# Loading the queries and keys of the first attention in a hybrid layer on eight cores: place and size of the transfers changed

## The chip, the cores and the metric

The kernel runs on 8 cores of one Trainium2 chip, four to a die. Each core runs the same program on its own inputs and exchanges nothing with the others. The metric is the device time of the slowest core in microseconds. The engines of a core are TensorE (PE), VectorE (DVE), ScalarE (ACT), GpSimd (POOL) and SyncE (SP), which here only waits and issues DMA transfers.

## The reference

The reference is one layer on x of shape (2, 1024, 256), float32:

```python
x = x + attn_a(layernorm(x), wq, wk, wv, wo)      # 32 query heads, 8 kv heads, head width 8, rotary, causal
x = x + ffn(layernorm(x), w_gate_up, w_down)      # 1024 inner columns, silu(gate) * up
x = x + attn_b(layernorm(x), Wq, bq, ...)         # 16 heads of width 16, causal, biases
x = x + ffn(layernorm(x), w_gate_up, w_down)
```

The first attention, the part the change touches:

```python
q = rope((x @ wq).reshape(B, N, 32, 8)); k = rope((x @ wk).reshape(B, N, 8, 8)); v = (x @ wv).reshape(B, N, 8, 8)
k = repeat(k, 4, axis=2); v = repeat(v, 4, axis=2)
scores = einsum('bhqd,bhkd->bhqk', q, k) / sqrt(8)
weight = softmax(where(causal, scores, -inf))
out = einsum('bhqk,bhkd->bhqd', weight, v).reshape(B, N, D) @ wo
```

## The kernel before

Four cores share one batch entry. Each computes the whole first attention and the first feed-forward of its 1024 rows, and then only its own quarter of the queries in the second attention and the second feed-forward.

**Precision.** The queries and keys of the first attention are split into three bf16 parts each, 24 rows for a head of width 8. They are computed tile by tile, transposed on TensorE, and stored to the scratch tensor `scratch_a` in HBM. From there SyncE loads them into `QT` and `KT` with the parts repeated in the order that the products need: 48 rows for a head, in two copies on partitions 0 to 47 and 64 to 111. Three more rows of `QT` hold minus the row maxima, split the same way, which SyncE copies in from `mT`.

**Groups and steps.** The first attention runs over 8 groups of 4 query heads (one kv head each). The sequence is cut into two halves (chunks) of 512 queries. The softmax needs the row maxima ahead, so each group has two passes over the scores:
- 40 score units, pieces ("S", g, n), in `scores` (lines 1420, 1425, mask 1400): TensorE computes 128 to 512 columns of scores into one of three banks, and VectorE takes their maxima (line 1025). After the units of a chunk VectorE negates and splits the maxima, TensorE transposes them (piece "M", line 1476), ScalarE copies them to `mT` (line 746), and SyncE's `load_max` (line 530) puts them into `QT`.
- 12 steps: transposed scores, pieces ("T", g, n), in `scores_T` (line 1445), exponentials on ScalarE (line 753), causal masks on GpSimd for the 8 diagonal steps (line 643), and the product with V, pieces ("V", g, step), in `weigh` (line 1461). Steps 0 to 3 belong to the first half, 4 to 11 to the second.

**The order.** `attention_a_plan` writes out one order for all engines. The score units of group g+1 are spread over the steps of the group before, from step 9 of group g-1 to step 8 of group g. Steps 9, 10 and 11 carry only four, three and one of the narrow first units. The max piece ("M", g+1, 0) stands in step 3 of group g, and ("M", g+1, 1) in step 11 of group g. So the first score unit of group 5, for one, stands in step 9 of group 3. It waits for that group's load on one of three semaphores, `A_LOADED[g % 3]`; `QT` has three slots in turn, `KT` one for each group.

**SyncE's queue.** SyncE works through one list in order, with a wait ahead of most entries. In round g it waits for ("M", g, 0) and issues its two max rows; then the load of group g+1; then a piece of the feed-forward weights (`load_weights`, line 545, rounds 0 to 5), for which GpSimd must have split the one before; then the max rows of ("M", g, 1) and a second weight piece. GpSimd splits weight piece 2g-1 behind its mask of step 0 of group g and piece 2g behind that of step 3, lines 631 and 633. A load is 24 transfers: for each half of the sequence and each of the two copies, three of queries (line 516: 48, 32 and 16 KB) and three of keys (line 520: 24, 16 and 8 KB), the latter read with a broadcast.

Of the kernel before, what the change touches and what calls it, by code (L numbers as in the profile page):

```python
# [27 lines left out]
CHUNKS = TILES // CHUNK  # L28
NT = CHUNK * P
# [9 lines left out]
HG = 4  # L39
# [4 lines left out]
DA, HEADS_A, KV_A = 8, 32, 8  # L44
GROUPS_A = HEADS_A // HG
NQ_A, NQK_A, NV_A = HEADS_A * DA, (HEADS_A + KV_A) * DA, KV_A * DA
ROW_A = PARTS * DA
BLOCKS_A = -(-(HEADS_A + KV_A) * ROW_A // P)
MAX_ROW = 48
ROWS_A = 64  # L50
Q_RUNS_A = [(0, 3, 0), (0, 2, 3 * DA), (0, 1, 5 * DA)]
K_RUNS_A = [(0, 3, 0), (1, 2, 3 * DA), (2, 1, 5 * DA)]
LOADS_A = 2 * (len(Q_RUNS_A) + len(K_RUNS_A))
# [213 lines left out]
def wait(eng, sem, value):  # L267

    if value > 0:
        eng.wait_ge(sem, value)  # L270


def hybrid_layer(nc, x_in, w_qkv_a_in, w_out_a_in, w_qkv_b_in, b_qkv_b_in, w_out_b_in, b_out_b_in,
# [5 lines left out]
    with ExitStack() as ctx:  # L279
# [88 lines left out]
        with ExitStack() as att_a_ctx:  # L368
# [4 lines left out]
            KT = att_a_sb("KT", [P, KV_A, SEQ], BF16)  # L373
# [106 lines left out]
        @block.sync  # L480
        def _(sp):
            for c in range(CHUNKS):
                sp.dma_start(x[:, c * CHUNK:(c + 1) * CHUNK, :],
                             x_rows[:, c * CHUNK:(c + 1) * CHUNK, :]).then_inc(s_x[c], 16)
            sp.dma_start(select[:, :], select_in).then_inc(s_in.own_rows, 16)
            sp.dma_start(mask_rows[:, :], mask_rows_in).then_inc(s_in.own_masks, 16)
            sp.dma_start(mask_cols_f[:, :], mask_cols_in).then_inc(s_in.own_masks, 16)
            sp.dma_start(w_out_a[:, :, :], w_out_a_in.rearrange("(k p) n -> p k n", p=P)).then_inc(s_in.wo_a, 16)
            sp.dma_start(w_qkv_b[:, :, :], w_qkv_b_in.rearrange("(k p) n -> p k n", p=P)).then_inc(s_in.wb, 16)
            sp.dma_start(w_out_b[:, :, :], w_out_b_in.rearrange("(k p) n -> p k n", p=P)).then_inc(s_in.wb, 16)  # L490
            sp.dma_start(bias_v[:, :], b_qkv_b_in[2 * DIM:3 * DIM].partition_broadcast(P)).then_inc(s_in.bias, 16)
            sp.dma_start(bias_out[:, :], b_out_b_in.partition_broadcast(P)).then_inc(s_in.bias, 16)

            def attention_a(s, q):

                rows = scratch_a.rearrange("(b p) t -> p b t", p=P)

                def store(tiles):
                    for u in range(*tiles, 2):
                        wait(sp, q.pt_copied, u + 2)  # L500
                        sp.dma_start(rows[:, :, u * P:(u + 2) * P],
                                     parts_T[:, :, u * P:(u + 2) * P]).then_inc(q.stored, 16)
                    wait(sp, q.stored, 16 * tiles[1] // 2)

                def load(g, chunks):

                    wait(sp, s.st_ready, 2 * STEPS * (g - 2))
                    src = scratch_a[g * HG * ROW_A:(g + 1) * HG * ROW_A, :].rearrange("(a b r) t -> r b a t", a=2, b=2)
                    head = (HEADS_A + g) * ROW_A
                    for c in chunks:  # L510
                        done = aa.early if g + c == 0 else A_LOADED[g % 3]
                        t = slice(c * NT, (c + 1) * NT)
                        for b in range(2):
                            for part, n, row in Q_RUNS_A:
                                row += b * ROWS_A
                                sp.dma_start(QT[row:row + n * DA, g % 3, c, :, :],  # L516
                                             src[part * DA:(part + n) * DA, b, :, t]).then_inc(done, 16)
                            for part, n, row in K_RUNS_A:
                                row += b * ROWS_A
                                sp.dma_start(KT[row:row + n * DA, g, t],  # L520
                                             scratch_a[head + part * DA:head + (part + 1) * DA, t].unsqueeze(0)
                                             .broadcast_to([n, DA, NT])).then_inc(done, 16)

                def load_max(g, c):

                    sp.wait_ge(s.mT_copied, CHUNKS * g + c + 1)
                    n = PARTS * HG // 2 * CHUNK
                    for b in range(2):
                        row = b * ROWS_A + MAX_ROW
                        sp.dma_start(QT[row:row + PARTS, g % 3, c, :, :].rearrange("r a t -> r (a t)"),  # L530
                                     mT[b * n:(b + 1) * n, :]).then_inc(s.m_loaded, 16)

                def load_weights(n):

                    wait(sp, s_in.split_low, n)
                    col = n * NT
                    if col < 2 * KC * INTER:
                        k, col = divmod(col, 2 * INTER)
                        src = w_gate_up_in[k * P:(k + 1) * P, col:col + NT]
                        dst = w_piece[:, :]  # L540
                    else:
                        m = (col - 2 * KC * INTER) // DIM
                        src = w_down_in[m * P:(m + 2) * P, :].rearrange("(m p) n -> p m n", p=P)
                        dst = w_piece[:, :].rearrange("p (m n) -> p m n", m=2)
                    sp.dma_start(dst, src).then_inc(s_in.w_piece, 16)


                store((0, CHUNK))
                sp.wait_ge(s_in.pad, 2)
                load(0, [0])  # L550
                store((CHUNK, TILES))
                load(0, [1])
                for g in range(GROUPS_A):
                    load_max(g, 0)
                    if g < GROUPS_A - 1:
                        load(g + 1, range(CHUNKS))
                    if g < W_GROUPS:
                        load_weights(W_EACH * g)
                    load_max(g, 1)
                    if g < W_GROUPS:  # L560
                        load_weights(W_EACH * g + 1)
                    if g == 1:
                        sp.dma_start(bias_cols[:, :, :].rearrange("p s f -> p (s f)"),
                                     b_qkv_b_in[0:2 * DIM].rearrange("(f p) -> p f", p=P),
                                     allow_slow_non_contiguous=True).then_inc(s_in.bias, 16)

            attention_a(aa, qa)
            for t in range(OWN_TILES):

                wait(sp, FFN[1].x_added, t + 1)  # L570
                sp.dma_start(out_rows[:, t, :], x_own[:, t, :]).then_inc(s_out.stored, 16)
            sp.wait_ge(s_out.stored, 16 * OWN_TILES)
# [749 lines left out]
        def _(pe):  # L1322
# [55 lines left out]
            def attention_a(s, q):  # L1378
# [27 lines left out]
                def scores(g, n):  # L1406
# [3 lines left out]
                        wait(pe, A_LOADED[0], 16 * LOADS_A)  # L1410
                    if g > 0 and n == 0:

                        wait(pe, A_LOADED[g % 3], 16 * LOADS_A * (CHUNKS * (g // 3 + 1) - (g % 3 == 0)))
                    bank = turn("S", g, n)
                    rows = slice(heads[0] % 2 * ROWS_A, heads[0] % 2 * ROWS_A + MAX_ROW)
                    diagonal = k0 + w == (i + 1) * P
# [426 lines left out]
```

## Time and profile before

| | us |
|---|---|
| median of 3 runs | 567.09 (564.38 to 570.78) |
| the profiled execution | 563.13 |
| its span on the slowest core, core 3 | 561.4 |
| spans of the 8 cores | 547.4 to 561.4 |
| busy on core 3: TensorE | 458.3 (82%) |
| VectorE | 340.1 (61%) |
| ScalarE | 266.6 (47%) |
| GpSimd | 80.0 (14%) |
| DMA queue of SyncE, packets | 16848, 13.35 MB |

The page and the views that follow are of core 3 of one profiled execution, where nothing else is said. A busy time says how long an engine had an instruction in work; a time in brackets behind a row is how long its engine had been idle before it and what ended that. PEclk is the clock granted to TensorE as a share of full speed: 1.00 is 2.4 GHz, 0.50 is 1.2 GHz, and a value between is the mean over a stretch that had both. SPq is SyncE's queue: its rows are the issues of transfers, not the transfers.

### The profile page before, as it was taken

How to read it: one execution, taken by the hardware profiler on the slowest of the kernel's cores; microseconds unless marked ns; L12 is line 12 of the kernel's file. 1: busy time of each engine (PE TensorE's matmuls, PEld its weight loads, DVE VectorE, ACT ScalarE, POOL GpSimd, SP SyncE). 2: the span in 40 equal slices, each digit the busy share in tenths (PEclk: the TensorE clock that was granted, in tenths of full speed). 3: DMA queues.
4: the chain of work that ended last, by engine and by line, in shares of the span. 5: the costliest groups of instructions: out<-in, count | busy, mean ns of one | idle time of the engine just before them, and what ended most of it. 6: DMA issues, size and time to landing. Idle time of an engine off the chain costs nothing.

```text
span 561.4 us, 9511 instructions; the slowest of 8 cores (547.4 to 561.4 us)
## 1 busy us (share of the span) xinstructions
PE 458.3 (82%) x3556; PEld 259.0 (46%) x3556; DVE 340.1 (61%) x812; ACT 266.6 (47%) x421; POOL 80.0 (14%) x123
## 2 busy tenths in 40 slices
PE   0764879699499695995969988998998998789788
PEld 0443333233143332332323322587986886455477
DVE  3675868668379395884865951546344467676333
ACT  2571323356357273572753687535054434356432
POOL 9100020022031140311401220120000000000000
PEclk9985565769799798997986999999998999699769
DMA  6133110102101011010110000000000000000000
GB/s 190 51 88 104 43 42 8 37 1 56 28 21 51 13 46 38 20 44 22 36 45 4 2 2 2 2 0 0 1 1 0 2 1 0 0 3 1 1 1 20
DMA packets 18206, 14.42 MB, mean 26 GB/s; under 512 B 4720, under 2 KB 16752, under 8 KB 18160
## 3 DMA queue, kind: packets, MB, share of 16 engines
q1 hardware_dynamic: 16848, 13.35, 8.4%
q8 instruction: 29, 0.48, 0.3%
q10 hardware_dynamic: 1312, 0.46, 0.3%
q14 instruction: 17, 0.14, 0.1%
HBM read 11.24 MB, written 2.36 MB: 24 GB/s over the span
## 4 chain that ended last, share of the span: by engine, by line
PE 47%; DVE 19%; SPq 16%; DMA 6%; issue 6%; ACT 5%; POOL 0%; ACTq 0%; DVEq 0%; POOLq 0%
PE PS L1547 15%; DVE mx L1025 11%; SPq L520 9%; PE PS L1461 8%; SPq L516 6%; PE PS L1420 4%; PE PS L1445 3%; DMA KT<-scratch_a 2%; PE PS L1400 2%; DMA w_qkv_a<-in_w_qkv_a 2%; PE PS L1620 2%; PE PS L1513 1%; DMA scratch_a<-attn_mem 1%; PE PS L1716 1%; PE PS L1696 1%
## 5 line engine op out<-in xcount | busy, mean ns | idle before, releaser
L1025 DVE TENSOR_REDUCE mx<-PS 128x1 f32<-128x512 f32 (+3 forms) x320 | 185.7, 631 | 84.5 <-PE PS L1400 72.3
L753 ACT ACTIVATE work<-PS 128x1024 f32<-128x1024 f32 (+1 forms) x192 | 147.4, 816 | 136.0 <-PE PS L1445 135.2
L1420 PE MATMUL PS<-KT,QT 48*128 48x512 bf16 (+3 forms) x320 | 93.7, 365 | 6.8 <-DMA KT<-scratch_a 3.1
L1461 PE MATMUL PS<-work,V 128*32 128x512 f32 (+3 forms) x768 | 93.8, 565 | 0.5 <-POOL work L643 0.3
L1445 PE MATMUL PS<-QT,KT 51*128 51x512 bf16 (+3 forms) x384 | 87.4, 358 | 4.7 <-ACT work L753 3.4
L643 POOL TENSOR_SCALAR_AFFINE_SELECT work<-work 128x512 f32<-128x512 f32 x64 | 40.3, 634 | 280.4 <-ACT work L753 280.4
L1425 PE MATMUL PS<-KT,QT 48*128 48x128 bf16 x256 | 46.5, 256 | 40.2 <-DMA KT<-scratch_a 39.0
L1420 PEld LDWEIGHTS PS<-KT,QT 48*128 48x128 bf16 x320 | 25.8, 98 | 87.6 <-DVE mx L1025 62.4
L1400 PE MATMUL PS<-mask_tri,mask_pick 64*128 64x128 bf16 (+1 forms) x384 | 61.4, 278 | 0.0
L1425 PEld LDWEIGHTS PS<-KT,QT 48*128 48x128 bf16 x256 | 21.9, 109 | 52.8 <-DMA KT<-scratch_a 37.2
L1547 PE MATMUL PS<-xnT_high,w_high 128*128 128x512 f32 (+1 forms) x96 | 36.0, 375 | 0.8 <-DVE xnT_low L976 0.5
L1119 DVE TENSOR_TENSOR h_sb<-gate_sb,PS 128x512 f32<-128x512 f32 (+1 forms) x24 | 14.3, 598 | 34.6 <-ACT gate_sb L784 34.6
L1547 PE MATMUL PS<-xnT_low,w_high 128*128 128x512 f32 (+1 forms) x96 | 35.1, 365 | 0.0
L1400 PEld LDWEIGHTS PS<-mask_tri,mask_pick 64*128 64x128 bf16 x384 | 32.3, 115 | 5.9 <-issue 1.4
L1547 PE MATMUL PS<-xnT_high,w_low 128*128 128x512 f32 (+1 forms) x96 | 35.0, 365 | 0.0
L784 ACT ACTIVATE gate_sb<-PS 128x512 f32<-128x512 f32 (+1 forms) x24 | 12.7, 528 | 46.7 <-PE PS L1547 46.7
L1445 PEld LDWEIGHTS PS<-QT,KT 51*128 51x128 bf16 x384 | 26.4, 99 | 17.9 <-ACT work L753 10.5
L835 ACT ACTIVATE PT_B<-PS 128x1024 f32<-128x1024 f32 (+3 forms) x32 | 22.0, 706 | 20.3 <-PE PS L1696 20.2
L1461 PEld LDWEIGHTS PS<-work,V 128*32 128x32 f32 x768 | 15.9, 113 | 20.9 <-issue 12.6
L1191 DVE CUSTOM_DVE_ANT_0 masked<-PS,mask_rows 128x512 bf16<-128x512 f32 x32 | 20.6, 688 | 7.3 <-PE PS L1666 7.3
L1547 PE MATMUL PS<-w_high,h_high 128*128 128x256 f32 x80 | 22.9, 286 | 0.0
L1547 PE MATMUL PS<-w_low,h_high 128*128 128x256 f32 x80 | 22.6, 283 | 0.0
(165 smaller groups left out, 649.5 us busy)
## 6 DMA issues: line engine op xcount, KB each, us to landing
scratch_a<-attn_mem SPq DMA_DIRECT2D x4, 512.0 KB, 3.3
w_piece<-in_w_gate_up SPq DMA_DIRECT2D x8, 256.0 KB, 2.6
QT<-scratch_a SPq DMA_DIRECT2D x32, 48.0 KB
x<-in_x SPq DMA_DIRECT2D x2, 512.0 KB, 8.2
QT<-scratch_a SPq DMA_DIRECT2D x32, 32.0 KB
w_piece<-in_w_down SPq DMA_DIRECT2D x4, 256.0 KB, 2.8
w_qkv_b<-in_w_qkv_b SPq DMA_DIRECT2D x1, 768.0 KB, 6.9
KT<-scratch_a SPq DMA_DIRECT2D x32, 24.0 KB
```

The source lines that it names most:

```text
L516: sp.dma_start(QT[row:row + n * DA, g % 3, c, :, :], src[part * DA:(part + n) * DA, b, :, t]).then_inc(done, 16)
L520: sp.dma_start(KT[row:row + n * DA, g, t], scratch_a[head + part * DA:head + (part + 1) * DA, t].unsqueeze(0) .broadcast_to([n, DA, NT])). ...
L643: nc.gpsimd.affine_select(out=t, in_=t, compare_op=ALU.is_ge, fill=0.0, base=0, pattern=[[0, HG], [1, P]], channel_multiplier=-1).then_inc ...
L753: nc.scalar.activation(PT[:, step % 3, 2 * half:2 * half + 2, off:NT], PS[:, 2 * half:2 * half + 2, off:NT], ACT.Exp, scale=SCALE_A).then_ ...
L835: nc.scalar.activation(dst[:, :, off:OWN], src[:, :, off:OWN], ACT.Exp, scale=SCALE_B).then_inc(s.exp_done, 1)
L1025: nc.vector.tensor_reduce(mx[:, c + half if c else 0, at:at + len(heads), i % CHUNK], PS[:, bank, 0:len(heads) * w].rearrange("p (h k) -> ...
L1400: last = nc.tensor.matmul(PS[:, bank, 0:n * w].rearrange("p (x k) -> p x k", k=w)[:, :, w - P:w], mask_pick[rows, half, :], mask_tri[rows, ...
L1420: last = nc.tensor.matmul(PS[:, bank, x0 * w:x0 * w + before], QT[rows, g % 3, i // CHUNK, h // 2, i % CHUNK * P:(i % CHUNK + 1) * P], KT[ ...
L1425: nc.tensor.matmul(PS[:, bank, x0 * w + before:(x0 + 1) * w], QT[rows, g % 3, i // CHUNK, h // 2, i % CHUNK * P:(i % CHUNK + 1) * P], KT[r ...
L1445: last = nc.tensor.matmul(PS[:, h, off:NT], KT[rows, g, j * P:(j + 1) * P], QT[rows, g % 3, c, half, off:NT], start=True, stop=True)
L1461: last = nc.tensor.matmul(PS[32 * h:32 * (h + 1), 6, off:NT], V[:, j, g, :], PT[:, step % 3, h, off:NT], start=(j == 0), stop=(j == 4 * c ...
L1547: mm = nc.tensor.matmul(dst, w[a], xs[b], start=start and a + b == 0, stop=stop and a == 1)
```

## The change

`load` handles a range of chunks in one transfer each instead of one transfer for each chunk, and takes the semaphore as an argument. Group 0 keeps its two loads of half a sequence each. Group 1 is loaded whole behind the first max rows of round 0. All later groups are loaded in round g as group g+2, behind the second max rows of that round and ahead of its second weight piece. The semaphore count that the score units wait for follows the smaller number of transfers.

```diff
-                def load(g, chunks):
+                def load(g, done, first, end):
 
                     wait(sp, s.st_ready, 2 * STEPS * (g - 2))
-                    src = scratch_a[g * HG * ROW_A:(g + 1) * HG * ROW_A, :].rearrange("(a b r) t -> r b a t", a=2, b=2)
+                    t = slice(first * NT, end * NT)
+                    src = scratch_a[g * HG * ROW_A:(g + 1) * HG * ROW_A, t].rearrange("(a b r) (c t) -> r b c a t", a=2, b=2, t=NT)
                     head = (HEADS_A + g) * ROW_A
-                    for c in chunks:
-                        done = aa.early if g + c == 0 else A_LOADED[g % 3]
-                        t = slice(c * NT, (c + 1) * NT)
-                        for b in range(2):
-                            for part, n, row in Q_RUNS_A:
-                                row += b * ROWS_A
-                                sp.dma_start(QT[row:row + n * DA, g % 3, c, :, :],
-                                             src[part * DA:(part + n) * DA, b, :, t]).then_inc(done, 16)
-                            for part, n, row in K_RUNS_A:
-                                row += b * ROWS_A
-                                sp.dma_start(KT[row:row + n * DA, g, t],
-                                             scratch_a[head + part * DA:head + (part + 1) * DA, t].unsqueeze(0)
-                                             .broadcast_to([n, DA, NT])).then_inc(done, 16)
+                    for b in range(2):
+                        for part, n, row in Q_RUNS_A:
+                            row += b * ROWS_A
+                            sp.dma_start(QT[row:row + n * DA, g % 3, first:end, :, :],
+                                         src[part * DA:(part + n) * DA, b, :, :, :]).then_inc(done, 16)
+                        for part, n, row in K_RUNS_A:
+                            row += b * ROWS_A
+                            sp.dma_start(KT[row:row + n * DA, g, t],
+                                         scratch_a[head + part * DA:head + (part + 1) * DA, t].unsqueeze(0)
+                                         .broadcast_to([n, DA, (end - first) * NT])).then_inc(done, 16)
...
                 store((0, CHUNK))
                 sp.wait_ge(s_in.pad, 2)
-                load(0, [0])
+                load(0, aa.early, 0, 1)
                 store((CHUNK, TILES))
-                load(0, [1])
+                load(0, A_LOADED[0], 1, CHUNKS)
                 for g in range(GROUPS_A):
                     load_max(g, 0)
-                    if g < GROUPS_A - 1:
-                        load(g + 1, range(CHUNKS))
+                    if g == 0:
+                        load(1, A_LOADED[1], 0, CHUNKS)
                     if g < W_GROUPS:
                         load_weights(W_EACH * g)
                     load_max(g, 1)
+                    if g + 2 < GROUPS_A:
+                        load(g + 2, A_LOADED[(g + 2) % 3], 0, CHUNKS)
                     if g < W_GROUPS:
                         load_weights(W_EACH * g + 1)
...
-                        wait(pe, A_LOADED[g % 3], 16 * LOADS_A * (CHUNKS * (g // 3 + 1) - (g % 3 == 0)))
+                        wait(pe, A_LOADED[g % 3], 16 * LOADS_A * (g // 3 + 1))
```

## Rows read from the trace of the kernel before

**Rows 1.** Cores: span and mean granted clock.
```profile
core 3: 561.4 us, clock 0.869
...
core 7: 558.5 us, clock 0.881
```

**Rows 2.** The page's part 4: the chain that ended last, by line.
```profile
PE PS L1547 15%; DVE mx L1025 11%; SPq L520 9%; PE PS L1461 8%; SPq L516 6%; PE PS L1420 4%; PE PS L1445 3%; DMA KT<-scratch_a 2%; PE PS L1400 2%; DMA w_qkv_a<-in_w_qkv_a 2%; PE PS L1620 2%; PE PS L1513 1%; DMA scratch_a<-attn_mem 1%; PE PS L1716 1%; PE PS L1696 1%
```

**Rows 3.** TensorE's waits (total, times, longest): two of core 3, then one of core 7.
```profile
PE PS L1425 <- DMA KT<-scratch_a: 39.0, 7, 7.6
...
PE PS L1476 <- DVE neg_m L1055: 4.2, 2, 2.3
...
PE PS L1425 <- DMA KT<-scratch_a: 40.0, 7, 7.5
```

**Rows 4.** Timeline of TensorE (start, us, line, operation): first scores, two V blocks.
```profile
45.78 0.41 PE L1425 MATMUL PS<-KT,QT 48*128 48x128 bf16 x4 [3.56 <-DMA KT<-scratch_a]
...
151.44 0.39 PE L1425 MATMUL PS<-KT,QT 48*128 48x128 bf16 x2 [7.59 <-DMA KT<-scratch_a]
...
187.44 0.39 PE L1425 MATMUL PS<-KT,QT 48*128 48x128 bf16 x2 [5.95 <-DMA KT<-scratch_a]
...
188.59 1.93 PE L1461 MATMUL PS<-work,V 128*32 128x512 f32 x8
...
192.77 1.07 PE L1461 MATMUL PS<-work,V 128*32 128x512 f32 x8
...
223.53 0.39 PE L1425 MATMUL PS<-KT,QT 48*128 48x128 bf16 x2 [5.77 <-DMA KT<-scratch_a]
```

**Rows 5.** Timeline of SyncE's queue, 201 to 222 us.
```profile
201.03 1.51 SPq L530 DMA_DIRECT2D QT<-mT  x2
206.79 0.36 SPq L545 DMA_DIRECT2D w_piece<-in_w_gate_up  x1
207.20 1.46 SPq L530 DMA_DIRECT2D QT<-mT  x2
208.71 1.42 SPq L516 DMA_DIRECT2D QT<-scratch_a  x3
...
220.30 1.92 SPq L520 DMA_DIRECT2D KT<-scratch_a  x3
```

**Rows 6.** Timeline of GpSimd: the splits of weight pieces 5 and 6.
```profile
198.63 0.61 POOL L631 CAST w_high<-w_piece 128x512 fp32r<-128x512 f32 x1
...
205.50 1.27 POOL L633 TENSOR_TENSOR w_low<-w_piece,w_high 128x512 fp32r<-128x512 f32 x1
```

**Rows 7.** Windows: us, then busy us of each engine, PEclk, DMA share, GB/s.
```profile
76.50:94.00 17.50, 15.83 (x106) 6.82 (x106) 13.15 (x30) 6.96 (x8) 0.00 (x0) 0.50 0.05 17
...
195.30:204.40 9.10, 8.31 (x87) 3.36 (x89) 7.97 (x17) 5.79 (x11) 4.32 (x7) 1.00 0.09 32
204.40:217.80 13.40, 12.99 (x122) 5.11 (x118) 12.34 (x23) 10.44 (x12) 2.82 (x4) 1.00 0.18 51
```

**Rows 8.** The same view: from a group's first score to the second max copy.
```profile
111.71:121.42 9.71, 9.71 (x69) 3.92 (x70) 4.36 (x12) 2.63 (x6) 1.90 (x3) 0.53 0.01 2
...
187.44:195.32 7.88, 7.88 (x69) 3.56 (x70) 4.27 (x12) 2.64 (x6) 1.42 (x3) 0.67 0.00 0
223.53:230.93 7.40, 7.12 (x69) 2.99 (x70) 4.09 (x12) 2.56 (x6) 1.42 (x3) 0.79 0.00 0
...
sum 50.27, PE 49.69 PEld 21.04 DVE 25.38 ACT 15.59 POOL 9.48; mean PE 8.28 PEld 3.51 DVE 4.23 ACT 2.60 POOL 1.58
```

**Rows 9.** Chain of waits: single issues, the 48 KB and the 16 KB query transfer.
```profile
212.18 0.41 SPq L516
...
213.09 0.44 SPq L516
```

**Rows 10.** Timeline of VectorE: the last maxima before group 4's wait.
```profile
181.34 1.29 DVE L1025 TENSOR_REDUCE mx<-PS 128x1 f32<-128x512 f32 x2 [0.23 <-PE PS L1400]
```

**Rows 11.** All issues of line 516: duration ns min/median/max.
```profile
L516 SPq DMA_DIRECT2D QT<-scratch_a x96: 317/415/1462, 37.5 to 291.8; - x96
```

## The prediction, made before the changed kernel was run

> **What bounds the kernel now.** I read the cores first: the slowest is core 3, with core 7 close behind [rows 1]. Its chain of waits gives SyncE's two load lines, L520 and L516, 9% and 6% of the span, together as much as the feed-forward matmuls, the line with the largest share [rows 2]. An engine that computes nothing stands on the path. The table of waits says who feels it: TensorE's first key matmul of a group, L1425, waits 39.0 us for KT in 7 waits, and no other wait inside the attention is above 4.2 us [rows 3]. TensorE's timeline splits the 39.0 [rows 4]: 3.56 us stand before group 0's first score, group 1 does not wait, and the other six waits, together 39.0 - 3.56 = 35.4 us, stand before the first scores of groups 2 to 7; group 3's is 7.59, group 4's 5.95, group 5's 5.77, which is the pattern of the rest.
>
> SyncE's timeline shows why, for group 5 [rows 5]. The issues stand in program order: max rows (3,1) at 201.03, weight piece 7 at 206.79, which waits for GpSimd's split of piece 6 (it ends at 205.50 + 1.27 [rows 6]), max rows (4,0) at 207.20, and only then, from 208.71, the 24 transfers of group 5. They take 208.71 to 220.30 + 1.92 = 222.22, 13.5 us at 0.56 us each, and TensorE resumes at 223.53. It was ready at 223.53 - 5.77 = 217.76. So the load is late because it starts late and because 24 issues take 13.5 us; its bytes are no limit, the DMA engines being 0.18 busy in that stretch [rows 7].
>
> The wait costs twice. In the stretch from the first score of the next group to the copy of the second max (steps 9 to 11 of a group, few score units) the mean granted clock is 0.53 for group 2, 0.67 for group 4, 0.79 for group 5: of the two levels, part at 1.2 GHz and part at 2.4; the following stretches of 9.1 and 13.4 us run at 1.00 [rows 7, 8]. What TensorE did before the fall was to sit in the wait.
>
> **The change, part by part.** (a) *Place.* The load of group g+2 goes into round g, right behind the second max rows, and no longer behind the next weight piece and the next round's first max rows. For group 5 that is 201.03 + 1.51 = 202.54 instead of 208.71, 6.2 us earlier; the name "two groups ahead" promises more than it is, because the old place was late in the same period. Its wait for the scores of group g-1 is over by then: those are consumed before weight piece 2g is issued. The order is the same for the groups around it.
>
> (b) *Number.* Groups 1 to 7 issue 12 transfers instead of 24. No row shows one of double length. Low end: the cost is per transfer, 12 x 0.56 = 6.7 us. High end: it follows the size, 13.5 us as before. I take the low end: the query transfer of 48 KB took 0.41 us, the one of 16 KB 0.44 [rows 9]. The last landing is some 1.3 us behind the last issue (222.22 to 223.53), I allow 2. So group 5 is there at 202.54 + 6.7 + 2 = 211.2, 6.5 us ahead of its need at 217.76. At the high end it is 218.0, 0.3 us late; with doubled bytes in the last transfer I allow 0.7 late in each of six groups, 4 us.
>
> (c) *What is queued behind.* Weight piece 7 now waits behind 12 issues and leaves at about 209.3 instead of 206.79 (216.1 at the high end). GpSimd needs it at the start of the next group, as it took piece 5 at 198.63 [rows 6], so one period later, at 227 with the 28.5 us forecast below. The slack is above 8 us; cost nothing, and if that cover went, GpSimd would hold the causal masks up by the lateness. Max rows (4,0) follow; their matmuls come one period after those of (3,0), at about 195.32 + 28.5 = 223.8 [rows 8]. Max rows (3,1) keep their place ahead of the load. Group 1's load loses half its issues and shortens no wait of TensorE: nothing.
>
> (d) *The wait.* It goes in full if nothing is late behind it. VectorE ended its backlog at 181.34 + 1.29 = 182.63, 1.1 us after TensorE stopped at 181.49 [rows 4, 10], and had nothing left to do in the wait. Gain 35.4 us. Next late is VectorE: 12.34 of 13.4 us busy in the last dense stretch [rows 7].
>
> (e) *The clock.* The six stretches sum to 50.27 us [rows 8]. Length times mean clock is what one would take if all of it scaled with a full clock: 9.71 x 0.53 = 5.15 for group 2, 7.40 x 0.79 = 5.85 for group 5. A V block of 8 matmuls shows that work here does scale, 1.93 us against 1.07 [rows 4]. VectorE sets a floor: 4.09 to 4.36 busy plus its 1.1 of backlog, 5.4. I take 6.0 for each, with the ends 5.4 and 7.4 (the shortest of the rows). Gain 50.3 - 36.0 = 14.3 us (17.9 to 5.9).
>
> Sum for core 3: 561.4 - 35.4 - 14.3 = 511.7. A period is then 6.0 + 9.1 + 13.4 = 28.5 us instead of the 36.1 between two of the waits' ends, 187.44 and 223.53. Core 7 waits 40.0 us on the same line [rows 3] from a span of 558.5; by the same sum it ends close to 512 as well, so the slowest core is at about 512. The profiled execution took 563.13 for its span of 561.4, 1.7 more: 513.5. That execution stands 0.7% below the median of the runs, 567.09, and I keep the ratio: **517 us**. Own range: with the low end of (e) 509.8 unscaled, with 7.4 there and 4 us of lateness 525.9, scaled 530.
>
> **The rivals.** *1: the wait goes, the clock credit does not.* The light steps might run at a mixed clock for another reason. For: from 76.5 to 94.0 the clock is 0.50 with no load waited for [rows 7]. Against: in all later groups it falls only around the wait. Only 35.4 us are gained: 561.4 - 35.4 + 1.7 = 527.7, scaled 531. Chance 0.09.
>
> *2: the long transfers cost more than double.* The queries' source now steps through part row, chunk and head. The wait returns from (217.76 - 2 - 202.54) / 12 = 1.10 us an issue; at 1.46, the longest single query issue in the trace [rows 11], group 5 lands at 222.1, 4.3 late, and the gain is 1.6 x 6 = 10 us and little clock: about 550 to 557. Against: the median of the 96 is 0.415 us, and the block of three that opens group 5 took 1.42 [rows 5]. Chance 0.04.
>
> *3: slower.* With the pauses gone the clock falls to 1.2 GHz inside the dense stretches and stays there, because TensorE keeps making short stops at its three score banks. TensorE is busy 8.31 + 12.99 = 21.3 us in them at 2.4 GHz; by the V blocks' 1.93 / 1.07 = 1.8 that becomes 38.3, with 9.7 for the light stretch a period of 48.0, 19.5 over the forecast. The 49.7 us gained are used up from 2.5 of the six groups; with all six, 513.5 + 117 = 630, scaled 635. For it speaks 76.5 to 94.0, TensorE 15.83 of 17.5 us busy at 0.50 throughout. Against it, the same ring of banks runs at 1.00 in 9.1 and 13.4 us of the later groups [rows 7]. Chance 0.03.
> Beside this rival stands a rule of the Trainium skill, "TensorE: Matmul & The Clock Gate", section "A second HAM failure mode: psum-queue depth-cycling": cycling through PSUM banks leaves many small idles between matmul groups, and from these alone the clock can oscillate. By that rule part of rival 3's price would be paid, without any long wait; the rows agree for group 0 and disagree for the groups after.
>
> *4: no change,* the loads being hidden on the cores that set the end. The waits of 39.0 and 40.0 us on cores 3 and 7 speak against it. Chance 0.02.
>
> **How the numbers follow.** The forecast has 0.82. The range 507 to 531 takes in the forecast's unknowns and rival 1, which leaves out rivals 2 to 4 and a tail, under 0.15. About 1% is what can be told from no change here, 561.4 to 572.8: slower is rival 3 and a nameless wait, 0.04; same is rival 4 and the edge of rival 2, 0.03; faster 0.93.
>
> **What the changed profile would show.** L1425 waiting for KT only for group 0, about 4 us (step d); 24 + 7 x 12 = 108 query and key issues instead of 192, at about 0.56 us (b; near 1.1 the high end); each block of 12 right behind the second max rows (a); max copies of the same kind 28 to 29 us apart; granted clock 1.00 from group 2 to group 6, and the core's mean above 0.9 (e); VectorE's share of the attention near 0.9; weight pieces landing ahead of GpSimd (c). It would be wrong if a wait of another name stood at steps 9 to 11, or if periods stayed above 30 us with the KT wait gone.

## The result, and the profile after

The changed kernel takes 520.89 us in the median of 4 runs (513.61 to 524.45), the kernel before 567.12 beside it. The ratio is 0.910, with a 95% interval of 0.898 to 0.922; it leaves out the two of the 4 runs (522.72 and 524.45 us) in which cores were slowed by a lower clock. On another chip the same pair gave 0.919 (0.914 to 0.925). The forecast was 517 us, or 0.912.

In the profiled execution of the changed kernel, which took 522.72 us, core 4 is the slowest, by a low clock in the last stages (shown in the next section but one). So its core 3 is read here beside core 3 of before [rows 1]. First the cores, with span and mean granted clock:

```profile
core 3: 510.9 us, clock 0.922
core 4: 520.9 us, clock 0.898
```

Core 3 went from 561.4 to 510.9 us; the sum had said 511.7. How much of that agreement is chance, the section on the prediction says. The page's chain of the slowest core, by line, answers [rows 2]:

```profile
PE PS L1547 16%; DVE mx L1025 16%; PE PS L1461 11%; PE PS L1420 6%; PE PS L1445 4%; PE PS L1400 2%; DMA w_qkv_a<-in_w_qkv_a 2%; PE PS L1469 2%; PE PS L1620 2%; PE PS L1716 2%; DMA scratch_a<-attn_mem 2%; PE PS L1650 2%; PE PS L1513 2%; PE PS L1696 2%; PE PS L1425 2%
```

Both load lines of SyncE are gone from it. The maxima on VectorE (L1025) rose from 11% to 16%, and the V products (L1461) from 8% to 11%. TensorE's waits on core 3 (total, times, longest), beside [rows 3]:

```profile
PE PS L1331 <- DMA w_qkv_a<-in_w_qkv_a: 12.3, 1, 12.3
PE PS L1420 <- DMA KT<-scratch_a: 4.3, 1, 4.3
...
PE PS L1420 <- DVE mx L1025: 4.1, 16, 0.4
PE PS L1476 <- DVE neg_m L1055: 3.8, 2, 2.0
PE PS L1425 <- DMA KT<-scratch_a: 3.6, 1, 3.6
```

Of the seven waits of L1425 for KT one is left, group 0's, with 3.6 us. The L1420 wait is for the second half of group 0, which the change leaves alone. SyncE's queue for the load of group 5 on core 3, beside [rows 5] (its load lines are now 514 and 518, max rows 528, weight pieces 543):

```profile
178.04 1.46 SPq L528 DMA_DIRECT2D QT<-mT  x2
179.55 2.20 SPq L514 DMA_DIRECT2D QT<-scratch_a  x3
181.79 1.94 SPq L518 DMA_DIRECT2D KT<-scratch_a  x3
183.79 2.18 SPq L514 DMA_DIRECT2D QT<-scratch_a  x3
186.01 1.95 SPq L518 DMA_DIRECT2D KT<-scratch_a  x3
188.00 0.40 SPq L543 DMA_DIRECT2D w_piece<-in_w_gate_up  x1
188.45 1.52 SPq L528 DMA_DIRECT2D QT<-mT  x2
```

The load stands where the forecast put it, behind max rows (3,1), and is issued in 187.96 - 179.55 = 8.4 us. A block of three queries takes 2.20 us where it took 1.35 to 1.42; a block of three keys takes 1.94, as before, with twice the bytes.

The windows of one whole period on core 3 (from one second max copy to the next: the stretches of 9.05, 13.4 and, at the end, the light one), and then one odd stretch; columns as in [rows 7, 8]:

```profile
143.54:152.59 9.05, 8.26 (x87) 3.33 (x88) 7.97 (x17) 5.74 (x10) 4.27 (x7) 1.00 0.10 34
152.59:166.00 13.41, 13.05 (x126) 5.40 (x125) 12.32 (x23) 10.45 (x12) 2.84 (x4) 1.00 0.23 66
166.00:172.34 6.34, 5.93 (x69) 2.52 (x66) 5.55 (x14) 3.25 (x6) 1.52 (x4) 1.00 0.00 0
201.13:211.21 10.08, 9.80 (x87) 3.79 (x88) 8.07 (x17) 5.75 (x11) 4.29 (x7) 0.83 0.17 45
143.54:172.34 28.80, 27.24 (x276) 11.25 (x276) 25.83 (x53) 19.45 (x28) 8.63 (x13) 1.00 0.14 41
```

The dense stretches are what they were, to 0.05 us. The pause is gone, and the light stretch went from a mean of 8.4 us at 0.53 to 0.79 to 6.34 at 1.00. A period takes 28.80 us where two of the old waits' ends were 36.1 apart.

A measure that no later stage disturbs is the time of six periods, from the first max copy of group 1 to that of group 7. It is read off ScalarE's timeline, here on core 3 of the changed kernel:

```profile
94.91 0.27 ACT L746 ACTIVATE mT<-PS 48x128 bf16<-48x128 bf16 x1 [1.56 <-PE PS L1476]
...
268.80 0.27 ACT L746 ACTIVATE mT<-PS 48x128 bf16<-48x128 bf16 x1 [0.28 <-PE PS L1476]
```

That is 173.9 us. The same two copies were 220.2 us apart on core 3 before and 213.7 on core 0, which now takes 174.9. Over all cores it was 210.4 to 221.5 us before and is 173.9 to 179.3 now. Five cores lie at 173.9 to 175.3, and cores 1, 2 and 6 at 179.1 to 179.3. They lose it in the first stretch, from the first to the second max copy of group 1. It takes 24.68 us on core 1 and 19.84 on core 3, with no load waited for on either and the clock low on both:

```profile
94.69:119.37 24.68, 24.23 (x152) 9.30 (x152) 15.41 (x32) 7.81 (x11) 2.31 (x4) 0.51 0.01 1
...
94.91:114.75 19.84, 18.47 (x151) 7.44 (x151) 15.14 (x32) 7.62 (x12) 2.10 (x4) 0.77 0.01 2
```

### The profile page after: what moved, and what is told of

Same layout as the page of the kernel before. It is cut to its first block, busy times and chain, and to the rows that moved or that the text cites. A ratio compares the mean times of both kernels' runs of the same rounds, so it can differ in the third digit from the quotient of the medians.

```text
span 520.9 us, 9427 instructions; the slowest of 8 cores (509.6 to 520.9 us)
## 1 busy us (share of the span) xinstructions
PE 449.4 (86%) x3556; PEld 256.4 (49%) x3556; DVE 340.8 (65%) x812; ACT 265.3 (51%) x421; POOL 80.3 (15%) x123
## 4 chain that ended last, share of the span: by engine, by line
PE 59%; DVE 24%; ACT 5%; DMA 5%; issue 5%; SPq 2%; ACTq 0%; DVEq 0%
PE PS L1547 16%; DVE mx L1025 16%; PE PS L1461 11%; PE PS L1420 6%; PE PS L1445 4%; PE PS L1400 2%; DMA w_qkv_a<-in_w_qkv_a 2%; PE PS L1469 2%; PE PS L1620 2%; PE PS L1716 2%; DMA scratch_a<-attn_mem 2%; PE PS L1650 2%; PE PS L1513 2%; PE PS L1696 2%; PE PS L1425 2%
## 5 line engine op out<-in xcount | busy, mean ns | idle before, releaser
L1025 DVE TENSOR_REDUCE mx<-PS 128x1 f32<-128x512 f32 (+3 forms) x320 | 185.3, 630 | 38.2 <-PE PS L1400 26.9
L1420 PE MATMUL PS<-KT,QT 48*128 48x512 bf16 (+3 forms) x320 | 91.5, 356 | 7.0 <-DVE mx L1025 3.8
L1461 PE MATMUL PS<-work,V 128*32 128x512 f32 (+3 forms) x768 | 87.3, 529 | 0.5 <-POOL work L643 0.3
L1445 PE MATMUL PS<-QT,KT 51*128 51x512 bf16 (+3 forms) x384 | 81.6, 346 | 4.7 <-ACT work L753 3.4
L1420 PEld LDWEIGHTS PS<-KT,QT 48*128 48x128 bf16 x320 | 25.5, 96 | 81.7 <-DVE mx L1025 68.3
L1400 PE MATMUL PS<-mask_tri,mask_pick 64*128 64x128 bf16 (+1 forms) x384 | 57.6, 260 | 0.0
L1425 PE MATMUL PS<-KT,QT 48*128 48x128 bf16 x256 | 43.3, 238 | 7.3 <-DMA KT<-scratch_a 5.1
L1119 DVE TENSOR_TENSOR h_sb<-gate_sb,PS 128x512 f32<-128x512 f32 (+1 forms) x24 | 14.3, 597 | 34.7 <-ACT gate_sb L784 34.7
L1445 PEld LDWEIGHTS PS<-QT,KT 51*128 51x128 bf16 x384 | 24.8, 96 | 18.2 <-ACT work L753 10.5
L1400 PEld LDWEIGHTS PS<-mask_tri,mask_pick 64*128 64x128 bf16 x384 | 29.5, 107 | 5.5 <-issue 1.2
L1425 PEld LDWEIGHTS PS<-KT,QT 48*128 48x128 bf16 x256 | 20.3, 101 | 20.6 <-DVE mx L1025 12.7
L1461 PEld LDWEIGHTS PS<-work,V 128*32 128x32 f32 x768 | 15.5, 110 | 19.7 <-issue 10.0
```

Source lines behind the costliest of these rows:

```text
L1025: nc.vector.tensor_reduce(mx[:, c + half if c else 0, at:at + len(heads), i % CHUNK], PS[:, bank, 0:len(heads) * w].rearrange("p (h k) -> ...
L1119: nc.vector.tensor_tensor(h_sb[:, m % 2, 0:nt], gate_sb[:, m % 2, 0:nt], PS[:, 3 + 2 * (m % 2), 0:nt], ALU.mult).then_inc(f.h_ready, 1)
L1400: last = nc.tensor.matmul(PS[:, bank, 0:n * w].rearrange("p (x k) -> p x k", k=w)[:, :, w - P:w], mask_pick[rows, half, :], mask_tri[rows, ...
L1420: last = nc.tensor.matmul(PS[:, bank, x0 * w:x0 * w + before], QT[rows, g % 3, i // CHUNK, h // 2, i % CHUNK * P:(i % CHUNK + 1) * P], KT[ ...
L1425: nc.tensor.matmul(PS[:, bank, x0 * w + before:(x0 + 1) * w], QT[rows, g % 3, i // CHUNK, h // 2, i % CHUNK * P:(i % CHUNK + 1) * P], KT[r ...
L1445: last = nc.tensor.matmul(PS[:, h, off:NT], KT[rows, g, j * P:(j + 1) * P], QT[rows, g % 3, c, half, off:NT], start=True, stop=True)
```

## The experiments

Two questions were open. How much did the place of the load do, and how much the number of its transfers? And is the second part of the gain really the clock that the wait let fall? A third follows from the result: what bounds a period now. "Six periods" below is the measure just described, of one profiled execution each. The ratio is taken against the kernel before on the same chip. Six periods leave out the stages behind the attention, which differ between the cores of one execution by some 9 us: 241.8 to 250.4 in the changed kernel.

**The place alone.** The kernel before, with its 24 short transfers, in the new place:

```diff
                     load_max(g, 0)
-                    if g < GROUPS_A - 1:
-                        load(g + 1, range(CHUNKS))
+                    if g == 0:
+                        load(1, range(CHUNKS))
...
                     load_max(g, 1)
+                    if g + 2 < GROUPS_A:
+                        load(g + 2, range(CHUNKS))
```

> The place alone: loads of 24 transfers, but issued behind the second max rows as in the changed kernel. Theory A (a load is late or in time by its own sum, nothing else): it starts 7.2 us after the second max copy, takes 13.5 us and lands 1.3 later, 22.0 us after that copy; the first score needs it 22.4 us after it. So it is just in time, waits of TensorE for KT in groups 2 to 7 under 1 us each, the clock stays high, period about 29 us, time within 5 us of the changed kernel, ratio to before 0.91 to 0.93. Rival B (fewer transfers did the work, the place little): waits of 3 us and more remain, ratio 0.95 to 0.98.

Measured: 520.94 us, ratio 0.924 (0.918 to 0.930); six periods 174.4 us on core 3 and 175.3 on core 0. TensorE's waits for KT, core 3 and then core 0; the longest of each line is group 0's (L1427 here is the old L1425):

```profile
PE PS L1427 <- DMA KT<-scratch_a: 8.4, 6, 5.2
...
PE PS L1427 <- DMA KT<-scratch_a: 4.9, 1, 4.9
```

Theory A. On core 3 the loads are late by (8.4 - 5.2) / 5 = 0.6 us in five groups, on core 0 by nothing. Single ones are later than the 1 us that theory A allowed: 1.2 us on core 3, 1.4 on core 7. All cores lie at 173.9 to 178.6 us, the changed kernel's at 173.9 to 179.3. So the place alone gives all that the changed kernel has, with next to no margin.

**The number alone.** The changed kernel with its 12 long transfers in the old place:

```diff
                     load_max(g, 0)
-                    if g == 0:
-                        load(1, A_LOADED[1], 0, CHUNKS)
+                    if g < GROUPS_A - 1:
+                        load(g + 1, A_LOADED[(g + 1) % 3], 0, CHUNKS)
...
-                    if g + 2 < GROUPS_A:
-                        load(g + 2, A_LOADED[(g + 2) % 3], 0, CHUNKS)
```

> The number alone: loads of 12 long transfers at the old place, behind the next weight piece and the next first max rows. Theory A: the load starts 13.4 us after the second max copy, takes the 8.2 us that the changed kernel shows and lands 1.8 later, at 23.4; needed at 22.4. About 1 us of wait in each of six groups, clock still high: 6 us above the changed kernel, ratio to before 0.92 to 0.93. Rival B (a wait of any length lets the clock fall, so a short wait costs as much again): light stretches of 7.4 us and more, ratio 0.94 or more. Rival C (only the place mattered): waits near 5 us, ratio 0.98 to 1.

Measured: 529.14 us, ratio 0.936 (0.928 to 0.944); six periods 178.7 us on core 3, 4.8 over the changed kernel. The forecast lateness of 1 us was 0.4 to 2.1, and the ratio came out some 0.01 above what theory A had said. Core 0's waits, and the windows of the light stretches behind two of them:

```profile
PE PS L1423 <- DMA KT<-scratch_a: 12.5, 6, 4.7
```

```profile
144.66:150.65 5.99, 5.71 (x69) 2.63 (x70) 4.10 (x12) 2.55 (x5) 1.42 (x3) 1.00 0.00 0
174.73:180.73 6.00, 5.71 (x69) 2.63 (x70) 4.09 (x12) 2.56 (x6) 1.42 (x3) 1.00 0.00 0
```

12.5 - 4.7 = 7.8 us of waits in five groups, and the stretch behind them is 6.0 us at 1.00. Rival B falls in this run: its short waits cost themselves and nothing more (the next run has one of 1.8 us that costs more). Core 0's six periods are 185.7 us all the same, the longest of the eight, because its first stretch took 24.75 us at 0.51. So either half of the change does nearly the whole work: on core 3 the number alone gives 41.5 of the 46.3 us. The two head starts, 6.2 and 5.1 us, do not add up, because a load can only stop being late.

**The wait filled with work.** To part the clock from the wait, the kernel before, with matmuls that nobody needs ahead of the wait, into the bank that the first score then overwrites:

```diff
+                    bank = turn("S", g, n)
                     if g > 0 and n == 0:
+                        if g > 1:
+                            for _ in range(22):
+                                nc.tensor.matmul(PS[:, bank, :], mask_pick[0:ROWS_A, 0, :],
+                                                 mask_tri[0:ROWS_A, 0, :].unsqueeze(1).broadcast_to([ROWS_A, 4, P]),
+                                                 start=True, stop=True)
                         wait(pe, A_LOADED[g % 3], ...)
```

> The kernel before, with 22 added matmuls of 512 columns (4.8 us at full clock) ahead of the wait for the load of groups 2 to 7, into the bank that the first score overwrites. They fill the wait with work and change nothing else. Theory A (the second cost of the wait is the clock that falls in it): the clock stays at full speed through the wait, the stretch behind it shrinks from 8.4 us in the mean to 6.4, the wait itself stays: period near 34.5 us, 10 to 12 us gained in all, ratio 0.975 to 0.985. Rival B (the stretch is long for another reason, VectorE or the waits on its banks): the stretch keeps its length, and the time is that of before or up to 5 us above it, ratio 1.00 to 1.01.

Measured: 561.23 us, ratio 0.994 (0.989 to 0.998): less than theory A had said. The cores tell why. On core 0 the fill covers the wait but for 0.3 to 0.5 us. Six periods took 202.7 us instead of 213.7, a gain of 11.0 that is the forecast's 10 to 12. On core 3 the waits are longer, 1.2 to 3.1 us stay open, and six periods took 216.5 instead of 220.2. Core 0 is the best case: over the eight cores the gain goes from 11.0 us to a loss of 2.5 on core 1. The slowest core sets the time, here core 7 with 216.8 instead of 218.6. The light stretch of each, core 0 and then two of core 3:

```profile
145.62:151.62 6.00, 5.71 (x69) 2.64 (x70) 4.10 (x12) 2.55 (x6) 1.42 (x3) 1.00 0.00 0
...
148.70:158.65 9.95, 9.95 (x69) 3.93 (x70) 4.36 (x12) 2.63 (x5) 1.90 (x3) 0.51 0.01 2
...
187.63:196.25 8.62, 8.62 (x69) 3.63 (x70) 4.36 (x12) 2.63 (x6) 1.90 (x3) 0.60 0.01 2
```

The same 69 matmuls take 6.00 us at a clock of 1.00, 8.62 at 0.60 and 9.95 at 0.51. VectorE has 4.10 to 4.36 us to do in all three and does not set their length. Rival B, that the stretch is long for another reason, falls on these rows. Where the clock falls, the windows ahead of the longest of these stretches show: the last of the added matmuls, the open wait, the first matmuls behind it.

```profile
143.00:145.60 2.60, 2.60 (x13) 0.94 (x10) 0.00 (x0) 0.00 (x0) 0.00 (x0) 1.00 0.19 48
145.60:148.70 3.10, 0.01 (x2) 0.01 (x1) 0.00 (x0) 0.00 (x0) 0.00 (x0) 0.92 0.08 23
148.70:152.00 3.30, 3.30 (x23) 1.18 (x25) 0.92 (x4) 0.81 (x1) 0.63 (x1) 0.50 0.00 0
```

The clock is at 1.00 under the added matmuls and goes down in the open wait.

**The wait filled further.** The same with 30 matmuls:

> As the run that fills the wait, with 30 matmuls instead of 22 (6.6 us at full clock), since 22 left 1.2 to 3.1 us of the wait open on cores 3 and 7 and the stretch behind it still ran partly at 1.2 GHz there, while on core 0, with 0.3 to 0.5 left open, it ran at 1.00 and took 6.3 us. Theory A (the clock falls with the wait): open wait below 1 us and the stretch at 6.3 us on all cores, period 34 to 35 us against 35 to 37.5 before; on cores 0, 2, 4 and 6 the fill is up to 1.5 us longer than the wait and takes that back. Ratio to before 0.975 to 0.99. Rival B (cores 3 and 7 lose the clock for another reason): their stretch stays at 7.5 us or more, ratio 0.99 to 1.01.

Measured: 557.96 us, ratio 0.989 (0.983 to 0.994), at the upper end of theory A's range. Core 7 has no wait above 0.6 us left, and its six periods took 209.5 us instead of 218.6 before. Its copies of the second maxima are 34.7 to 35.4 us apart. Core 3, slow in the run before, now has periods of 34.8 to 36.1 us from group 3 on, but lost it all once. The fill ahead of group 2's wait, in TensorE's timeline:

```profile
111.55 12.98 PE L1415 MATMUL PS<-mask_tri,mask_pick 64*128 64x512 bf16 x30
```

There the clock was at half speed as the fill began, and 30 matmuls took 12.98 us instead of 6.6. Its six periods took 221.1 us. No wait was open there: it is the low clock of the first stretch again, as on core 1 of the changed kernel, and the added matmuls made it dearer. On the seven other cores six periods took 207.6 to 210.4 us, with the stretches behind the filled waits at 1.00. So the fill shows the mechanism on seven of eight cores but is no remedy: it makes the long wait certain in order to keep the clock.

**VectorE relieved: half of the maxima left out.**

```diff
-                                            PS[:, bank, 0:len(heads) * w].rearrange("p (h k) -> p h k", k=w),
+                                            PS[:, bank, 0:len(heads) * w].rearrange("p (h k) -> p h k", k=w)[:, :, 0:w // 2],
```

> The changed kernel, with the maxima taken over the first half of each unit's columns only (the rest of the maxima is left out). This takes some 0.25 us off each of 40 reductions of a group, VectorE from 25.8 us of a period to about 16. Theory A (VectorE bounds the period now that the loads are in time): the period falls from 28.8 us to about 26, where TensorE, busy 27.2 us by the modelled ends, takes over; 15 to 20 us gained in all, ratio to before 0.875 to 0.885. Rival B (TensorE bounds it already): under 5 us gained, ratio 0.90 to 0.91.

Measured: 495.14 us, ratio 0.875 (0.868 to 0.883). One period on core 3:

```profile
139.03:165.08 26.05, 25.42 (x276) 10.81 (x278) 16.96 (x54) 19.27 (x28) 8.64 (x13) 1.00 0.14 46
```

The period falls from 28.80 to 26.05 us, and TensorE is then busy 25.42 of them. That is theory A's number. But VectorE lost 25.83 - 16.96 = 8.9 us of work for these 2.75, so it was the bound only for the first part of them. Nor is TensorE's busy time a firm floor: the same 276 matmuls were busy 27.24 us in the changed kernel and 25.42 here, so the longer time holds delays that the rows do not name.

**VectorE relieved: the negation of the maxima on GpSimd.** This one computes the same result. The four small operations behind each half group's maxima become five on GpSimd:

```diff
+            def negate_parts(g, c):
...
+                nc.gpsimd.tensor_tensor(neg_all[:, :, :], zero_m[:, :, :], m, ALU.subtract).then_inc(aa.negated, 1)
+                pool.wait_ge(aa.negated, n + 1)
+                nc.gpsimd.tensor_copy(neg_m[:, :, 0, :], neg_all[:, :, :]).then_inc(aa.neg_step, 1)
...
+            for what, g, n in PLAN_A:
+                if what == "T" and n % 2 and n // 2 in DIAGONAL:
+                    mask_step(g, n // 2)
+                elif what == "S":
+                    for c in range(CHUNKS):
+                        if n == UNITS_OF_CHUNK[c][-1]:
+                            negate_parts(g, c)
```

> The changed kernel, with the negation and three-way split of the maxima (four of VectorE's small operations for each half group, 2.8 us busy of a period of 28.8) moved to GpSimd as five operations, between its masks. Same result. Theory A (VectorE bounds the period, now that the loads are in time): the period falls by 2 to 2.8 us to 26 to 27, 12 to 18 us in all, ratio to before 0.885 to 0.905. Rival B (TensorE, busy 27.2 of the period by modelled ends, bounds it): period 28.5 or more, ratio as for the changed kernel, 0.91 to 0.925. Rival C (GpSimd's answers are late for the max transpose in step 3 or 11, or its negation holds up a mask): TensorE waits for neg_m or work from GpSimd, ratio 0.92 or above.

Measured: 517.56 us, ratio 0.913 (0.909 to 0.918). A period on core 3, and TensorE's waits for GpSimd there:

```profile
145.47:173.63 28.16, 27.19 (x276) 11.36 (x274) 23.71 (x45) 19.46 (x28) 10.63 (x23) 1.00 0.14 42
```

```profile
PE PS L1484 <- POOL neg_m L667: 4.9, 2, 2.5
...
PE PS L1469 <- POOL work L642: 0.6, 2, 0.3
```

28.16 us lies between the 26 to 27 of theory A and the 28.5 of rival B, so neither had the period right; the ratio is rival B's. With 2.1 us less VectorE work the period loses 0.64. Cut into two parts, from the second max copy to the next first one and from there to the next second one, it says where. The rows are both parts here, the second part of the changed kernel (its first is the row of 9.05 us above), and both parts with the halved maxima:

```profile
145.47:153.93 8.46, 8.26 (x87) 3.37 (x86) 6.74 (x13) 5.79 (x11) 5.32 (x12) 1.00 0.10 34
153.93:173.63 19.70, 18.93 (x191) 7.99 (x190) 16.97 (x32) 13.67 (x18) 5.31 (x12) 1.00 0.15 45
...
152.59:172.34 19.75, 18.98 (x191) 7.92 (x190) 17.86 (x36) 13.71 (x18) 4.36 (x7) 1.00 0.16 45
...
139.03:147.48 8.45, 8.29 (x89) 3.50 (x89) 6.02 (x18) 7.38 (x10) 1.77 (x2) 1.00 0.25 73
147.48:165.08 17.60, 17.13 (x191) 7.31 (x189) 10.94 (x36) 11.90 (x20) 6.88 (x11) 1.00 0.09 32
```

Nearly the whole gain stands in the first part, 8.46 us instead of 9.05, where VectorE has 1.2 us less to do; the halved maxima gain the same 0.6 there. In the second part 0.9 us less VectorE work brings 0.05 us, and only the halved maxima, with 6.9 us less, shorten it, to 17.60. So the gain does not simply follow VectorE's work, and what bounds the second part stays open. Rival C has no part in the steady periods: the 4.9 us are group 0's two max transposes, which waited 3.8 us for VectorE in the changed kernel.

**Both once more, on one chip.**

> The changed kernel once more, on the same chip as the run with the negation on GpSimd. Expected: 0.91 to 0.925 of the kernel before, six periods from the max copy (1,0) to (7,0) in 173 to 176 us on an undisturbed core.

Measured: 518.94 us, ratio 0.919 (0.914 to 0.925); six periods 174.3 us on core 0 and 173.7 on core 5.

> The version with the negation on GpSimd once more, for a direct comparison with the changed kernel. Its first profile has a period of 28.15 us against 28.80. Theory A (the two engines bound the period together, so 2.1 us less on VectorE are worth 0.65): 6 periods and the shorter tail give 4 to 6 us, ratio 0.007 to 0.011 below that of the changed kernel. Rival B (the 0.65 us are those of one chip): the two ratios within 0.003.

Measured: 518.30 us, ratio 0.920 (0.915 to 0.925); six periods 171.9 us on core 0 and 169.1 on core 5. The attention stage is 2.4 to 4.6 us shorter again, over all cores 169.1 to 171.9 us against 173.7 to 177.5, and the time of the slowest core does not show it. Whether this version beats the changed kernel stays open; it is a tie.

**The queries in halves again.** Keys in one transfer for both halves, queries in two, 18 transfers a load, in the new place:

```diff
-                            sp.dma_start(QT[row:row + n * DA, g % 3, first:end, :, :],
-                                         src[part * DA:(part + n) * DA, b, :, :, :]).then_inc(done, 16)
+                            for c in range(first, end):
+                                sp.dma_start(QT[row:row + n * DA, g % 3, c, :, :],
+                                             src[part * DA:(part + n) * DA, b, c - first, :, :]).then_inc(done, 16)
```

> The changed kernel with the queries again in one transfer for each half, and only the keys in one for both: 18 transfers of a load instead of 12. Theory A (the issue of a long query transfer costs more for its shape, one dimension more, not for its bytes): the queries go back to 0.35 to 0.45 us an issue, the keys stay at 0.62, a load is issued in 8.0 to 9.2 us instead of 8.2. It still lands 4 us ahead of its need, so the time is that of the changed kernel within 3 us. Rival B (the sequencer or the queue is slower in the new place whatever the shape): queries stay at 0.7 us, a load takes 12 us, still in time.

Measured: two runs, 521.48 and 546.54 us, which says little of the time. Its periods on core 0 are 28.8 us with one exception, as those of the changed kernel. SyncE's queue on core 0 (515 queries, 519 keys):

```profile
148.90 2.43 SPq L515 DMA_DIRECT2D QT<-scratch_a  x6
151.36 1.91 SPq L519 DMA_DIRECT2D KT<-scratch_a  x3
153.32 2.30 SPq L515 DMA_DIRECT2D QT<-scratch_a  x6
155.66 1.86 SPq L519 DMA_DIRECT2D KT<-scratch_a  x3
```

A query issue is back at 2.43 / 6 = 0.41 us, and the load takes 157.52 - 148.90 = 8.6 us with 18 issues against 8.3 with 12 on core 0 of the changed kernel. That is theory A on this core. On core 3, where the short query issues are slower, the load takes 149.61 to 159.22, 9.6 us against 8.4, which is above theory A's range:

```profile
149.61 2.83 SPq L515 DMA_DIRECT2D QT<-scratch_a  x6
...
157.30 1.92 SPq L519 DMA_DIRECT2D KT<-scratch_a  x3
```

So of the 5.1 us by which core 3's load became shorter, joining the keys bought 3.9 and joining the queries 1.2; on core 0 the queries brought 0.3. The long query transfer has, beside the dimension, twice as many pieces of 1 KB. That 48 KB and 16 KB, with three times the pieces, cost the same [rows 9] speaks for the dimension; no run parts the two.

## Why the prediction was right, and where it was off

**(a) Place: right.** The load of group 5 starts 179.55 - 172.34 = 7.2 us behind the second max copy, as 202.54 - 195.32 had said.

**(b) Number: right in kind, mis-sized.** 12 x 0.56 = 6.7 us was the term, and 8.4 us on core 3, 0.70 an issue, is what it measured. The argument was that 48 and 16 KB cost the same to issue; that holds for the keys, which cost nothing more. But the long query transfer is not only longer, it has one dimension more, and took 0.2 to 0.4 us more an issue. The prediction named this dimension in rival 2 and left it out of the sum. It did not matter for the time, since 1.7 us came out of a margin of 6.5.

**(c) What is queued behind: right.** Weight piece 7 left at 188.00, and GpSimd took it at 204.44. No wait of GpSimd on a weight piece appeared.

**(d) The wait: right.** 35.4 us were forecast for core 3 and all six waits are gone; nothing took their place.

**(e) The clock: right, and 2 us too large.** The stretch was put at 6.0 us. That is what it measures where a short wait precedes it (6.00 us at 1.00). In the changed kernel it is 6.34: 6 x 0.34 = 2.0 us. That VectorE's backlog now reaches into it is argued, not shown. For it speaks that VectorE is busy 5.55 us in it instead of 4.10, and that TensorE's waits for maxima (L1420 and L1425 for mx) rose on core 3 from 3.5 to 5.9 us in all. Against it, the second part of a period kept its length with 0.9 us less VectorE work. Six periods were forecast at 220.2 - 49.7 = 170.5 us on core 3 and took 173.9. Another 1.0 of the difference is the odd stretch shown above, 201.13 to 211.21, 10.08 us instead of 9.05 at a clock of 0.83. The rest, some 0.4, is not traced.

**The rivals.** Rival 1 (no clock credit) is refuted by the stretch's 6.34 us and by the filled waits. Rivals 2 and 4 did not come: no wait for KT is left in groups 2 to 7. Rival 3 came in a small form. Every core has one or two stretches in the six periods in which the clock falls for a few us although nothing waits for a load, and each costs 1.0 to 1.4 us. The clock was foreseen at 1.00 from group 2 to group 6; that check missed by these. Beside them, on cores 1, 2 and 6 the half clock of group 0 went on through the first stretch, 24.7 us instead of 19.8, with TensorE busy 24.23 of 24.68 us on core 1. That is rival 3's own picture, for one stretch, and costs 4.9 us. The change does not bring it: it stands in the runs with the place alone (core 1) and the number alone (core 0) too, and on core 3 of the kernel before with 30 added matmuls, where no wait was open. Why it strikes one core and not another is open. The rule of the Trainium skill beside rival 3 ("TensorE: Matmul & The Clock Gate", section "A second HAM failure mode: psum-queue depth-cycling") says that small idles between matmul groups alone can make the clock oscillate. The trace agrees with it here as far as the clock fell, to 0.83 in the mean, in the stretch shown above, in which TensorE waited for no load and was busy 9.80 of 10.08 us. That small idles are the cause no run shows. These short falls cost a core 1 to 2.4 us in this kernel, not a changed sign.

**The last step, from core 3 to the time,** was right by luck more than by its working. Cores 3 and 7 were to end at about 512 and set the time. They did end at 510.9 and 511.7, but on core 3 two misses cancel. Up to the end of the six periods it is 4.0 us behind the sum (3.4 in the periods, 0.6 ahead of them). The rest, from the first max copy of group 7 on, took 242.1 us instead of 246.8, in stages that the change leaves alone. Behind the last max copy the same 1410 matmuls ran at a mean clock of 0.92 before and 0.96 after:

```profile
334.42:561.40 226.98, 201.72 (x1410) 149.76 (x1410) 112.25 (x314) 102.26 (x180) 8.37 (x15) 0.92 0.01 2
...
288.65:510.90 222.25, 196.00 (x1410) 146.33 (x1410) 112.07 (x314) 101.99 (x180) 8.37 (x15) 0.96 0.01 2
```

And the slowest core was another, core 4 with 520.9, whose clock was low in the last stages. From 475 to 507 us, core 4 and then core 3 of the same execution:

```profile
475.00:507.00 32.00, 25.47 (x167) 18.85 (x165) 9.68 (x32) 11.36 (x22) 0.00 (x0) 0.57 0.00 1
...
475.00:507.00 32.00, 26.61 (x229) 23.60 (x222) 13.30 (x40) 12.01 (x28) 0.00 (x0) 0.89 0.01 4
```

Core 4 gets through 167 matmuls where core 3 gets through 229. Core 4's six periods took 175.3 us, among the shorter ones, but its rest took 250.4 where the other seven have 241.8 to 242.1. So the late stages decide here which core is last. The scale of 0.7% put on the sum happened to cover it.

## What to carry to other kernels

When an engine that computes nothing stands in the chain of waits, write down for one period when its work starts, how long it takes to issue and when it is needed. Moving the start past two entries of its queue ended this wait but for 0.6 us a group on core 3, and shortening the issue left 0.4 to 2.1; doing both ended it, and bought mostly margin. Add the clock to the price of a TensorE wait of several us: here 35 us of waits cost another 12 us in the matmuls behind them, and the row that shows it is the granted clock of the stretch after the wait. Join transfers where the joined pattern keeps its number of dimensions, and look at the issue times of each shape.

## What the runs showed of the hardware that was not expected

- The issue time of a transfer on SyncE went with its shape, not with its bytes. On core 4 of the changed kernel single query issues of 64 and 32 KB, with one dimension more, took 0.62 and 0.68 us:

```profile
240.70 0.62 SPq L514 DMA_DIRECT2D QT<-scratch_a  x1
241.36 0.68 SPq L514 DMA_DIRECT2D QT<-scratch_a  x1
```

  Before, 48 and 16 KB took 0.41 and 0.44 [rows 9]. A block of three keys took 1.94 us on core 3 at double the bytes, against 1.92 to 1.97 before.
- Cores of one program differ in it. The median short query issue of the kernel before took 0.415 us on core 3 [rows 11] and 0.317 on core 0 of the same execution. It was 0.414 to 0.415 us on the four odd cores, whose six periods took 217.7 to 221.5 us, and 0.317 to 0.321 on the even ones, with 210.4 to 213.7. Core 3 was last among the odd ones by its later stages, 246.8 us against 241.8 to 244.2. With the longer transfers the medians are alike, 0.668 to 0.669 us on all eight cores. Core 0 of the kernel before:

```profile
L516 SPq DMA_DIRECT2D QT<-scratch_a x96: 291/317/712, 40.2 to 289.1; - x96
```

- What a wait does to the clock does not follow from its length alone. With the number alone, waits of 1.6 and 2.1 us left the stretches shown behind them at 1.00. Behind 22 matmuls that had kept TensorE busy, a wait of 3.1 us was followed by a stretch at 0.51, and one of 1.8 us by a stretch at 0.60.
